# Patch embedding of a vision tower: two of three row blocks of the extra pixel columns copied by ScalarE and GpSimd instead of DMA

## What was changed

The nine extra columns of the 84 partitions are split by rows into 32, 32 and 20. The first 32 go to partitions 96 to 127 of plane part 0 by a ScalarE copy out of `RAW`, the next 32 to the same partitions of part 1 by a GpSimd copy. The last 20 still go through `ST` and two DMAs of 12 partitions each (four rows are sent twice, and their weights are zero the second time), to partitions 84 to 95. The contraction becomes 128 rows. New entries `m` stand in `SLOT`, two for each chunk, and some entries of ScalarE's copies move; a ring buffer is loaded again only when GpSimd's new copy is done too, and TensorE waits for it as well.

```diff
     ROWS = C * PATCH
-    EXTRA = ROWS // 2
-    KROWS = ROWS + EXTRA
+    MOVED = 32
+    LEFT = 2 * MOVED
+    SPARE = 12
+    KROWS = ROWS + SPARE + MOVED
+    AGAIN = 2 * SPARE - (ROWS - LEFT)
...
-        SLOT = ["S b", "C 0 3", "C 0 0", "T a", "U b", "C 0 1", "w 0", "Z b", "P b", "C 0 2", "W 0", "N a", "K 0", "X a",
-                "E a", "O b", "C 1 3", "C 1 0", "w 1", "A a", "C 1 1", "H b", "V a", "C 1 2", "W 1", "C 2 0", "J b", "C 2 3",
-                "w 2", "C 2 1", "L b", "C 2 2", "W 2", "C 3 0", "c a", "Y b", "C 3 3", "w 3", "C 3 1", "d a", "F a", "M b",
-                "D a", "I a", "C 3 2", "W 3", "v a", "Q b", "R b", "K 1"]
+        SLOT = ["S b", "C 0 3", "C 0 0", "T a", "U b", "C 0 1", "w 0", "m 0 1", "Z b", "P b", "N a", "K 0", "X a",
+                "E a", "m 0 0", "C 0 2", "W 0", "O b", "C 1 3", "C 1 0", "w 1", "m 1 1", "A a", "C 1 1", "H b",
+                "m 1 0", "V a", "C 1 2", "W 1", "C 2 0", "J b", "C 2 3", "w 2", "m 2 1", "C 2 1", "L b", "m 2 0",
+                "C 2 2", "W 2", "C 3 0", "c a", "Y b", "C 3 3", "w 3", "m 3 1", "C 3 1", "d a", "F a", "M b",
+                "D a", "I a", "m 3 0", "C 3 2", "W 3", "v a", "Q b", "R b", "K 1"]
...
                 sp.wait_ge(*copied.done(n))
-                sp.wait_ge(*staged.done(n))
+                sp.wait_ge(*moved.done(n))
...
                 for a in range(2):
-                    pool.dma_start(area(slice(ROWS, KROWS), k // 4, a, m0, m0 + CCOL // 2),
-                                 ST[EXTRA * a:EXTRA * a + EXTRA, n % 2, :, :, :]).then_inc(extras[n % 2].sem, 16)
+                    r0 = (LEFT, ROWS - SPARE)[a]
+                    pool.dma_start(area(slice(ROWS, ROWS + SPARE), k // 4, a, m0, m0 + CCOL // 2),
+                                   ST[r0:r0 + SPARE, n % 2, :, :, :]).then_inc(extras[n % 2].sem, 16)
+
+            def stage_m(k, m, hy):
+
+                if m not in (1,):
+                    return
+                n = CHUNKS * hy + k
+                m0 = CCOL // 2 * (k % 4)
+                px = RAW[MOVED * m:MOVED * m + MOVED, n % RING, :].rearrange("p (m r q) -> p m r q", r=2, q=PATCH)
+                pool.tensor_copy(area(slice(ROWS + SPARE, KROWS), k // 4, m, m0, m0 + CCOL // 2).rearrange("p m j r -> p m r j"),
+                                 px[:, :, :, PASSES:PATCH]).then_inc(moved.sem, 1)
+                pool.wait_ge(*moved.done(n))
...
+            def stage_m(k, m, hy):
+
+                if m not in (0,):
+                    return
+                n = CHUNKS * hy + k
+                m0 = CCOL // 2 * (k % 4)
+                px = RAW[MOVED * m:MOVED * m + MOVED, n % RING, :].rearrange("p (m r q) -> p m r q", r=2, q=PATCH)
+                act.activation(
+                    area(slice(ROWS + SPARE, KROWS), k // 4, m, m0, m0 + CCOL // 2).rearrange("p m j r -> p m r j"),
+                    px[:, :, :, PASSES:PATCH], ACT.Copy)
...
-            dve.tensor_copy(WP[:, 0:REST, ROWS:KROWS], wn[:, PASSES:PATCH, 0:EXTRA])
-            last = dve.tensor_copy(WP[:, REST:2 * REST, ROWS:KROWS], wn[:, PASSES:PATCH, EXTRA:ROWS])
+            extra = wn[:, PASSES:PATCH, :]
+            dve.memset(WP[:, REST:2 * REST, ROWS:ROWS + AGAIN], 0.0)
+            dve.tensor_copy(WP[:, 0:REST, ROWS:ROWS + SPARE], extra[:, :, LEFT:LEFT + SPARE])
+            dve.tensor_copy(WP[:, REST:2 * REST, ROWS + AGAIN:ROWS + SPARE], extra[:, :, LEFT + SPARE:ROWS])
+            dve.tensor_copy(WP[:, 0:REST, ROWS + SPARE:KROWS], extra[:, :, 0:MOVED])
+            last = dve.tensor_copy(WP[:, REST:2 * REST, ROWS + SPARE:KROWS], extra[:, :, MOVED:LEFT])
...
                     pe.wait_ge(*copied.done(CHUNKS * i + 4 * half + 3))
+                    pe.wait_ge(*moved.done(CHUNKS * i + 4 * half + 3))
```

More of the change, by code:

```diff
@@ L283, in vit_tower @@
         staged = count("staged")
+        moved = count("moved")
         extras = [count(f"extras{a}", 32) for a in range(2)]
@@ L367, in slot @@
                         keep.append((s, (int(w[0]), i)))
-                elif s in "CWw":
+                elif s in "CWwm":
                     n = int(w[0])
@@ L387, in iteration @@
                             stages[s](*w)
-                        if tokens_at and tokens and s not in "KCWw":
+                        if tokens_at and tokens and s not in "KCWwm":
                             tokens_at(s, i, a, u)
@@ L580, in _ @@
                 stage_w(k, 0)
+                for m in range(2):
+                    stage_m(k, m, 0)
             pool.wait_ge(*consts_done.done(0))
-            run(pool, {"C": stage_C, "w": stage_w, "N": stage_N, "X": stage_X, "H": stage_H, "Y": stage_Y, "M": stage_M})
+            run(pool, {"C": stage_C, "w": stage_w, "m": stage_m, "N": stage_N, "X": stage_X, "H": stage_H, "Y": stage_Y, "M": stage_M})
             pool.wait_ge(*mb_ready.done(0))
@@ L797, in stage_C @@
                     ins.then_inc(copied.sem, 1)
+            def stage_m(k, m, hy):
[7 more added lines that the diff above has]
+                    px[:, :, :, PASSES:PATCH], ACT.Copy)
             for k in range(4):
                 for piece in range(C):
+                    if piece == 2:
+                        for m in range(2):
+                            stage_m(k, m, 0)
                     stage_C(k, piece, 0)
-            run(act, {"C": stage_C, "T": stage_T, "X": stage_X, "E": stage_E, "F": stage_F, "D": stage_D, "I": stage_I,
+            run(act, {"C": stage_C, "m": stage_m, "T": stage_T, "X": stage_X, "E": stage_E, "F": stage_F, "D": stage_D, "I": stage_I,
                       "U": stage_U, "P": stage_P, "H": stage_H, "L": stage_L, "Q": stage_Q, "R": stage_R})
```

## What the kernel has to compute

```python
# X (128, 3, 224, 224) float32; 8 x 8 patches of 28 x 28 pixels, IN_D = 3 * 28 * 28 = 2352; HID = 128
patches = X.reshape(B, C, N_PATCHES, PATCH, N_PATCHES, PATCH)
patches = patches.transpose(0, 2, 4, 1, 3, 5).reshape(B, N_PATCHES * N_PATCHES, IN_D)
tokens = jnp.einsum('bpi,hi->bph', patches, W) + b
tokens = jnp.concatenate([cls, tokens], axis=1) * pos_embed[None, :, :]
...
h = h + attention(layernorm(h)); h = h + experts(layernorm(h))   # shortened
```

## The kernel as it stood

| | |
|---|---|
| time, median of 3 runs | 1054.3 us (1051.46 to 1064.69) |
| profiled execution | 1051.86 us, span 1050.1 us |
| TensorE busy | 754.0 us (72%) |
| VectorE, ScalarE, GpSimd busy | 550.6, 445.2, 479.6 us |
| granted TensorE clock, mean | 0.854 |
| transfers | 126.31 MB, mean 120 GB/s |

### One profiled run, no edit

How to read it: one execution, slowest core, us unless ns; L and a number is a source line. 1 busy time by engine, 2 the same in 40 slices (tenths; PEclk the granted TensorE clock), 3 DMA queues, 4 the chain that set the end, 5 groups by cost and what they waited for, 6 DMA issues and landing times.

```text
span 1050.1 us, 9698 instructions
## 1 busy us (share of the span) xinstructions
PE 754.0 (72%) x2872; PEld 402.8 (38%) x2872; DVE 550.6 (52%) x1238; ACT 445.2 (42%) x729; POOL 479.6 (46%) x486
## 2 busy tenths in 40 slices
PE   0168479979998998999989986533223898777940
PEld 0123134525543454445445543322113544444420
DVE  0210147748777776876786776764778232221210
ACT  0534356637665665666657433220440332222310
POOL 2232344535444553554554322261103437887775
PEclk9778689989999999999999997866555798888985
DMA  9799999999999999999998120000100113333332
GB/s 218 144 191 189 187 189 188 192 181 184 196 193 192 189 200 201 182 196 198 191 197 189 36 60 21 0 21 18 9 4 20 35 50 57 56 57 64 59 33 25
DMA packets 135647, 126.31 MB, mean 120 GB/s; under 512 B 17588, under 2 KB 125996, under 8 KB 135468
## 3 DMA queue, kind: packets, MB, share of 16 engines
q1 hardware_dynamic: 113600, 91.27, 43.0%
q0 software_dynamic: 19456, 33.44, 17.8%
q10 hardware_dynamic: 2540, 0.99, 0.5%
HBM read 87.92 MB, written 12.98 MB: 96 GB/s over the span
## 4 chain that ended last, share of the span: by engine, by line
PE 31%; DMA 19%; POOL 15%; DVE 14%; issue 10%; ACT 6%; SPq 3%; ACTq 1%; another core or an unknown queue 0%; DVEq 0%; POOLq 0%
DMA XS<-in_x 15%; PE bank L1325 13%; POOL out L616 9%; POOL XS L605 4%; SPq L417 3%; ACT XS L793 3%; ACT XS L811 2%; DVE Y L949 2%; PE bank L1423 2%; PE bank L1391 2%; DVE XR L891 2%; PE bank L1394 2%; PE bank L1408 2%; PE bank L1454 2%; PE bank L1531 1%
## 5 line engine op out<-in xcount | busy, mean ns | idle before, releaser
L1325 PE MATMUL bank<-XS,WT 126*128 126x512 f32 (+1 forms) x608 | 316.1, 656 | 38.8 <-DMA XS<-XS 38.8
L793 ACT ACTIVATE XS<-XS 84x1152 f32<-84x1152 f32 (+1 forms) x192 | 188.6, 1026 | 71.9 <-DMA XS<-in_x 70.4
L1325 PEld LDWEIGHTS bank<-XS,WT 126*128 126x128 f32 (+1 forms) x608 | 114.6, 197 | 178.1 <-issue 177.0
L562 POOL COPY XS<-XS 84x1152 f32<-84x1152 f32 x64 | 89.8, 1403 | 107.0 <-DMA XS<-in_x 103.3
L616 POOL DMA_INDIRECT out<-XS x64 | 106.8, 1669 | 24.8 <-issue 18.6
L605 POOL DMA_INDIRECT XS<-token_rows,XS x64 | 63.5, 992 | 90.4 <-issue 62.5
L575 POOL DMA_DIRECT2D XS<-XS x128 | 71.5, 561 | 65.9 <-PE bank L1325 51.0
L836 ACT ACTIVATE XS<-bank,VT 128x512 f32<-128x512 f32 x64 | 44.0, 687 | 94.8 <-PE bank L1531 76.7
L949 DVE TENSOR_TENSOR_SCAN Y<-qdec,XT 128x512 f32<-128x512 f32 (+1 forms) x68 | 77.4, 1159 | 8.7 <-ACT XT L680 8.7
L1531 PE MATMUL bank<-XS 128*128 128x512 f32 x128 | 65.8, 661 | 0.0
L955 DVE SCALAR_TENSOR_TENSOR ET<-Y,ema_c,ET 128x512 f32<-128x512 f32 (+1 forms) x68 | 62.5, 919 | 1.8
(11 more groups left out here) (229 smaller groups left out, 1294.4 us busy)
## 6 DMA issues: line engine op xcount, KB each, us to landing
XS<-in_x SPq DMA_DIRECT2D x192, 392.0 KB
XS<-XS POOLq DMA_DIRECT2D x128, 189.0 KB, 8.9
out<-O SPq DMA_DIRECT2D x16, 256.0 KB, 11.7
token_rows<-XR SPq DMA_DIRECT2D x16, 256.0 KB, 12.2
XS<-in_L_ffn_W SPq DMA_DIRECT2D x16, 256.0 KB
XS<-in_L_tok_W SPq DMA_DIRECT2D x1, 1176.0 KB, 10.5
XS<-token_rows,XS POOLq DMA_INDIRECT x64
out<-XS POOLq DMA_INDIRECT x64
```

What stands on the lines that cost most here:

```text
L562: pool.tensor_copy(ST[0:ROWS, n % 2, :, :, :].rearrange("p m j r -> p m r j"), px[:, :, :, PASSES:PATCH])\
L793: ins = act.activation(area(slice(0, ROWS), k // 4, piece, m0, m0 + CCOL // 2).rearrange("p m j r -> p m r j"), px[:, :, :, REST * piece:m ...
L1325: ins = pe.matmul(TOK[half][:, :], WT[rows, t, :], area(rows, half, t // REST)[:, :, t % REST, :], start=(t == 0), stop=(t == PASSES - 1))
```

## Expected

Transfers were taken to bound the pixel stage, with TensorE close behind. Savings of 19 us in steady half rows and 20 us in the first five gave 1054 - 39 = 1015 us, in 8 cases of 10 between 990 and 1043.

## Measured

Change in run time: +1.3%.

The changed kernel takes 1062.12 us (median of 10 runs, 1057.27 to 1072.83) beside 1052.47 us before (10 runs): the ratio is 1.0126, with a 95% interval of 1.0076 to 1.0176. It is slower by about 1.3%, which is clear of the noise and less than 2%. The profiled execution took 1061.53 us, with a span of 1059.7 us.

What follows compares the result with a forecast made beforehand.

Steps and rivals of the forecast that it cites:

- The transfers bounded the stage before: Pixel stage: transfers bound it, two big queues holding the DMA engines 75.8% and 20.8%; a half row takes 34.3 us.
- The on-chip copies' 20.8% of DMA time: Steady half rows: 42 partitions become 12, removing 14.9% of the DMA time, 5.1 us of each half row, leaving 29.2 us.
- The limit behind the transfers: Steady half rows: TensorE's 31.6 us plus about 1 us of waits; 1.7 us saved in each of some 11, 19 us.
- nothing changed behind the stage: After the pixel stage: the change was to alter nothing there; no gain or loss counted.
- they fit: Each half row: four copies of about 1.0 us on ScalarE, four of about 1.4 us on GpSimd, fit beside existing work.
- The way to a slower kernel that the prediction named: Copies delay attention steps and load buffers some 5 us a half row; about 1045 us; slower by over 2%: 0.07.
- The rival: Theory from the experiments, not the prediction: ScalarE's new copies delay its own attention steps; no chance given.
- The gain at the start: First five half rows: little attention there, so each keeps some 4 us of the transfer saving, 20 us together.

## Looking back

### Why the prediction was wrong

**What happened.** 1015 us were forecast (990 to 1043) and 1062.12 us measured, beside 1052.47 us before. The kernel became 1.3% slower (ratio 1.0126, 1.0076 to 1.0176) because the new GpSimd copies hold up VectorE, and VectorE's work, done strictly in order, lengthens the half row once the transfers do not set it. In eight steady half rows VectorE ran the same 456 instructions in 237.58 us in place of 211.40 us, and the half row grew from 35.8 to 37.5 us. With GpSimd's copy replaced by a fill of the same elements at the same places, which reads nothing, VectorE needed 208.05 us, the half row 34.4 us, and the kernel 1029.1 us, inside that range. With GpSimd's copy alone put back on DMA, the kernel took 1032.17 us.

**What was right.** The transfers bounded the stage before (DMA share 0.97). The on-chip copies' 20.8% of DMA time fell by 14.5 points; 14.9 were forecast. The limit behind the transfers was also placed nearly right: TensorE's work and about 1 us of waits, 32.6 us, was forecast for a half row against 34.3 us before, 1.7 us less. Without GpSimd's read it was 34.4 us against 35.8 us, 1.4 us less; both absolute figures were too low since loads counted in a window of 120 us gave too short a half row. The agreement is partly luck: TensorE was 6.0 us less busy in eight half rows (259.66 and 265.61 us) at a clock of 1.00 in place of 0.98, and the forecast had no such term. And nothing changed behind the stage: 9.0 of the 9.6 us that the span grew were lost when the last half row's tokens left PSUM.

**The step that failed.** The prediction priced the new copies by their length on their own engines: four of about 1.0 us on ScalarE and four of about 1.4 us on GpSimd in each half row, engines busy 21.5 and 17.4 us of 34.3, so "they fit". What they cost VectorE was not in the sum at all. GpSimd did have the time; the price fell on VectorE. A scan of 1.2 us across which a copy lay took up to 2.21 us, and the addition of the residual took 1693 ns in place of 691 ns, in all eight half rows. Together the new copies cost VectorE 22.4 us in eight half rows, 2.8 us in each, against 1.4 us that the freed transfers could give. Another 3.7 us came from GpSimd's old gather, which now lies across a normalisation in every half row and not in every second one. The way to a slower kernel that the prediction named, copies that delay the attention steps of their own engines (about 1045 us), had the delay of the steps right and its source wrong.

The Trainium skill, on the page "SBUF — State Buffer", section "SBUF: two separate sides", says that VectorE and GpSimd share one pair of SBUF ports as an exclusive lock for a whole instruction, and that a VectorE instruction with two SBUF inputs contends there only with a GpSimd instruction that reads SBUF. By that rule the runs come out as they did: with a reading copy beside it the addition took 1693 ns, with a fill across it 0.69 us.

**It could have been seen.** The profile before had the sign: the product behind the scan averaged 970 ns there, and 745 ns where GpSimd's reads lay elsewhere. In eight of 32 it took up to 1660 ns, each time with GpSimd's subtraction (`QT<-QT,XT`) beside it. GpSimd's old gather held others: a two-input product (`QT<-TH,QT`) took 1783 ns where one of the same form (`X<-QT,XT`) took 692 ns. And VectorE was busy 211.40 of 286.64 us, third behind the transfers and TensorE.

**The rival.** ScalarE's copy is not the cause by itself: kept alone, it leaves the kernel at 1032.17 us. But it is not free either. A copy of 32 partitions took 1306 ns; the 1026 ns that the prediction used was a mean over two shapes, 1318 ns for the 84 x 1152 pieces and 454 ns for the small ones (190 to 550 us). With both blocks on ScalarE the kernel took 1079.3 us, and ScalarE led the chain of work. GpSimd's copy kept, with ScalarE's block on DMA, gave half rows of 35.6 us in a kernel of 1062.55 us, which lost its time in the first half rows, to loads. So the 37.5 us of the change need both copies: with GpSimd's copy in place, eight half rows are 14.6 us longer with ScalarE's copy than with its block on DMA. VectorE was 8.9 us and TensorE 6.3 us busier then; how the 14.6 us arise no run shows.

**The gain at the start.** 20 us were forecast for the first half rows. The sixth half row's tokens came 9.7 us earlier with the change, and 16.5 us earlier without GpSimd's read (253.66 us in place of 270.19 us). So about 7 us of this gain went with GpSimd's read too. The rest was too high a guess: even without the hold the kernel was about 22 us faster than before (1029.1 and 1051.08 us), not 39 us.

**What stays open.** TensorE was busy 6.7 us less in the eight half rows without GpSimd's read (259.66 and 266.36 us), at a granted clock of 1.00 and not 0.98. These 6.7 us are part of the 24.2 us that the eight half rows fell, and no run separates them from the hold there. The hold costs time without them too: with GpSimd's copy kept and ScalarE's block on DMA the clock was 1.00 and TensorE busy 260.06 us, and the eight half rows were still 8.6 us longer than with ScalarE's copy kept and GpSimd's block on DMA.

### What to carry to other kernels

Before work is moved to GpSimd, look for VectorE instructions with two SBUF inputs, and for those like the normalisations here, that would run beside it, and price the copy as time of VectorE too: in this kernel a reading copy of 1.28 us could cost VectorE about 1.0 us. A changed order of work also brings an engine's older work beside other instructions. A group whose mean is well above that of its shortest members, in a profile where nothing is waited for, is the sign of such a hold. When the engine that bounds a stage is relieved, rank all the others by busy time and by their order of work, not only the next one.

### What the runs showed of the hardware

A GpSimd fill of 32 partitions by 1152 elements (1211 ns) did not slow the scan, the product or the addition, all with two SBUF inputs (1206, 745 and 692 ns), while a copy of the same shape held them: the addition took 1693 ns. Instructions with one large SBUF input were held by a reading copy too: a normalisation of 332 ns took up to 1329 ns beside the old gather. In one place a fill held such a one-input instruction, 1.27 us in place of 0.17 us. The hold goes both ways: the copies of 32 x 1152 took 1280 ns in the median and up to 2077 ns. A copy's time went by the elements of a partition, not by the partitions: 32 partitions took ScalarE 1306 ns and 84 partitions 1318 ns.

TensorE's granted clock fell in the changed kernel in some half rows, after short waits for the other engines; the windows of its trace show one such place:

```profile
340.00:372.00 32.00, 27.84 (x88) 13.20 (x86) 26.34 (x50) 24.82 (x32) 21.23 (x21) 1.00 0.80 150
372.00:378.00 6.00, 6.00 (x24) 4.83 (x24) 2.25 (x6) 3.09 (x9) 2.39 (x3) 0.55 1.01 182
```

In the 32 us before, TensorE was busy 27.84 us and had waited 1.67, 1.14 and 1.35 us for VectorE and ScalarE; then the clock was mostly at the lower of its two levels (1.2 GHz) for some 6 us. With GpSimd's copy or its read taken away, the granted clock was 1.00 over eight half rows, and also with ScalarE's copy alone taken away.
